# A recommendation tower on one core: two sets of PSUM banks, second gram behind the first, late ids by transfer

### Which function is being tuned?

```python
e = jnp.stack([tbl_0[ids[:, 0]], ..., tbl_25[ids[:, 25]]], axis=1)
combined = jnp.concatenate([dense_features[:, None, :], e], axis=1)       # 512 x 27 x 128
interactions = jnp.einsum('bnd,bmd->bnm', combined, combined)
z = jnp.concatenate([dense_features, interactions[:, _TRIU_I, _TRIU_J]], axis=1)
h = jnp.concatenate([z, dense_features], axis=1)                          # 512 x 607
h = jnp.maximum(h @ W_top1 + b_top1, 0.0)                                 # 512
h = jnp.maximum(h @ W_top2 + b_top2, 0.0)                                 # 256
y = h @ W_top3                                                            # 1
```

### What does the change do?

PSUM is divided into two sets of four banks. Gram 0 uses the first, grams 1 to 3 the second; turned rows and the first layer use the banks of the set that the gram of that time doesn't. Gram 1 runs right behind gram 0, first layers 0 and 1 run in a row behind both, and each gram is spread whole. The ids of the last two hot pairs are no longer spread by TensorE: a 16-bit copy is broadcast by a transfer behind chunk 7. The dense features arrive already turned. The low part of a chunk is made in two pieces, with a one-hot between. The low part of the first weights gets its own buffer and is made mostly in the hot phase. `feats` writes runs of four neighbours in `featT` where it wrote single elements 32 apart. The ScalarE copies of six hot tables for tile 0 come earlier.

```diff
+SPREAD_PAIRS = 3
+SPREAD_AFTER = 1
+IDS_AFTER = 7
+LOW_CUT = 2
-TURNS_IN = [{2: (2, 2), 4: (2, 3)}, {1: (3, 0), 3: (3, 1)}, {0: (3, 2), 4: (3, 3)}]
+TURNS_IN = [{}, {3: (2, 3)}, {1: (3, 2)}]
+TURN_H1_AFTER = 2
-W_EARLY = 4
+W_LOW_AFTER = {7: [0], 8: [1], 9: [2], 10: [3]}
+HOT_EARLY = 9
+def low_pieces(q):
+    ends = sorted({0, min(LOW_CUT, blocks_of(q)), blocks_of(q)})
+    return list(zip(ends, ends[1:]))
...
+        late_ids_all = sb("late_ids_all", [HOT_P, HOT - SPREAD, BATCH], INT16)
+        w_dots_lo = sb("w_dots_lo", [P, FULL, H1], FP32R)
...
-        turned = ps("turned", [P, 2, GROUP, P])
-        gram = ps("gram", [P, GRAM_BANKS, H1])
-        layer = ps("layer", [P, H1])
-        h1_turned = ps("h1_turned", [P, K2, P])
+        first_set = ps("first_set", [P, GRAM_BANKS, H1])
+        second_set = ps("second_set", [P, GRAM_BANKS, H1])
+        grams = [first_set, second_set, second_set, second_set]
+        def turned(t):
+            banks = second_set if t < 2 else first_set
+            return banks[:, 0:2, :].rearrange("p i (g b) -> p i g b", b=P)
+        layer = first_set[:, 2, :]
+        h1_turned = first_set[:, 3, :].rearrange("p (k b) -> p k b", b=P)
...
             for q in range(len(CHUNKS)):                                  # SyncE
                 load_hot(q)
                 if q == DENSE_AFTER:
-                    sp.dma_start(dense_rows[:, :, :], dense.rearrange("(p t) d -> p t d", t=TILES))...
+                    sp.dma_start(denseT[:, :, :], dense_cols.rearrange("d (t b) -> d t b", b=P))...
+                if q == IDS_AFTER:
+                    sp.dma_start(late_ids_all..., late_ids...broadcast_to([HOT_P, (HOT - SPREAD) * BATCH])...
...
                 hot(q)                                                    # TensorE
-                if q in SPREAD_AFTER:
-                    spread_ids(SPREAD_AFTER[q])
+                if q == SPREAD_AFTER:
+                    spread_ids(2)
                 if q == DENSE_AFTER:
-                    for t in range(TILES):
-                        last = nc.tensor.transpose(dense_turned_at[:, t, :], dense_rows[:, t, :], ident[:, :])
...
             dot_inputs(0)
             dot_banks(0, 0, GRAM_BANKS)
+            pe.wait_ge(hotT_ready, PAIRS)
+            dot_inputs(1)
+            dot_banks(1, 0, GRAM_BANKS)
+            pe.wait_ge(dots_vec, 1)
+            pe.wait_ge(dots_act, 1)
             turn(2, 0)
             turn(2, 1)
-            first_layer_dense(0)
-            dot_inputs(1)
-            dot_banks(1, 0, GRAM_BANKS // 2)
-            dot_banks(1, GRAM_BANKS // 2, GRAM_BANKS)
-            first_layer(0, dense_done=True)
+            first_layer(0)
+            turn(2, 2)
+            first_layer(1)
             dot_inputs(2)
-            dot_banks(2, 0, GRAM_BANKS // 2)
-            turn_h1(0)
-            dot_banks(2, GRAM_BANKS // 2, GRAM_BANKS)
-            first_layer(1)
+            dot_banks(2, 0, GRAM_BANKS)
             second_layer(0)
+            turn(3, 0)
+            turn(3, 1)
             first_layer(2)
             second_layer(1)
+            turn(3, 3)
             dot_inputs(3)
...
-            spread_banks(slice(0, GRAM_BANKS // 2), 1).then_inc(half_act, 1)   # ScalarE
-            spread_banks(slice(GRAM_BANKS // 2, GRAM_BANKS), 2).then_inc(dots_act, 1)
+            spread(0)
             dots_upper(0)
+            spread(1)
+            dots_upper(1)
             feats(2, 1)
...
-                hot_onehots(q, range(1))                                   # VectorE
-                hot_lower(q)
-                hot_onehots(q, range(1, vec_blocks(q)))
+                for n, (a, b) in enumerate(low_pieces(q)):
+                    hot_onehots(q, range(n, n + 1))
+                    hot_lower(q, a, b)
+                hot_onehots(q, range(len(low_pieces(q)), vec_blocks(q)))
...
-                nc.vector.tensor_copy(featT_by_feat[t % 2][:, at:at + GROUP], turned[:, 0, :, :])...
+                nc.vector.tensor_copy(featT[t % 2][:, :, at:at + GROUP], turned(t)[:, 0, :, :].rearrange("d g b -> d b g")...
...
+            spread(0)
             dots_lower(0)
+            spread(1)
+            feats(2, 0)
+            dots_lower(1)
+            h1_copy(0)
+            feats(2, 2)
             feats_again(2)
             dense_feat(2)
-            feats(2, 0)
-            spread(1)
-            feats(2, 2)
-            h1_copy(0)
-            dots_lower(1)
+            h1_copy(1)
             spread(2)
             dots_lower(2)
+            last_layer(0)
+            feats(3, 0)
```

More of the change, by code:

```diff
@@ L8 @@
 INT32 = mybir.dt.int32
+INT16 = mybir.dt.int16
 ALU = mybir.AluOpType
@@ L49 @@
 DENSE_AFTER = 2
-SPREAD_AFTER = {1: 2, 3: 3, 5: 4}
+SPREAD_PAIRS = 3
+SPREAD_AFTER = 1
+IDS_AFTER = 7
+SPREAD = sum(len(pair) for pair in HOT_PAIRS[:SPREAD_PAIRS])
+LOW_CUT = 2
 TURN_AFTER = {2: [(0, 0)], 3: [(0, 1)], 4: [(0, 2)], 5: [(0, 3)], 7: [(1, 0)], 8: [(1, 1)], 10: [(1, 2), (1, 3)]}
@@ L92, in used_to, with low_to @@
     return sum(blocks_of(i) for i in range(q)) + c
+def low_pieces(q):
+    ends = sorted({0, min(LOW_CUT, blocks_of(q)), blocks_of(q)})
+    return list(zip(ends, ends[1:]))
+def low_to(q, n=0):
+    return sum(len(low_pieces(i)) for i in range(q)) + n
 def vec_blocks(q):
@@ L133, in strip_rows, with build @@
     return out + [(u, v - 1, pair_row(u, v)) for v in range(1, LONE) for u in range(v)]
-def build(nc, ids, hot_ids, tables, dense, w1, w_strips, b1, w2, b2, w3, out):
+def build(nc, ids, hot_ids, late_ids, tables, dense_cols, w1, w_strips, b1, w2, b2, w3, out):
     ctx = ExitStack()
@@ L181, in build @@
         w_dots_hi = sb("w_dots_hi", [P, STEPS, H1], FP32R)
-        before = w_dots_hi[0:HOT, W_SPARE:STEPS, :].rearrange("p k n -> p (k n)")
+        before = w_dots_hi[0:SPREAD, W_SPARE:STEPS, :].rearrange("p k n -> p (k n)")
         hot_ids_row = before[:, 0:BATCH]
-        pick = before[:, BATCH:BATCH + HOT * HOT_P].rearrange("p (h q) -> p h q", q=HOT_P)
-        w_dots_lo = onehot[:, :, :, :].rearrange("p i h b -> p (i h b)")[:, 0:STEPS * H1].rearrange(
-            "p (k n) -> p k n", n=H1)
+        pick = before[:, BATCH:BATCH + SPREAD * HOT_P].rearrange("p (h q) -> p h q", q=HOT_P)
+        w_dots_lo = sb("w_dots_lo", [P, FULL, H1], FP32R)
         w_mid = sb("w_mid", [P, K2, H2])
@@ L200, in build @@
         y_all = sb("y_all", [P, TILES])
-        turned = ps("turned", [P, 2, GROUP, P])
-        gram = ps("gram", [P, GRAM_BANKS, H1])
-        layer = ps("layer", [P, H1])
-        h1_turned = ps("h1_turned", [P, K2, P])
[L206 to L212, removed]
+        first_set = ps("first_set", [P, GRAM_BANKS, H1])
[6 more added lines that the diff above has]
+        h1_turned = first_set[:, 3, :].rearrange("p (k b) -> p k b", b=P)
+        layer2 = first_set[:, 3, 0:H2]
+        hot_sum = [[second_set[:, 2, :], second_set[:, 3, :]], [first_set[:, 2, :], first_set[:, 3, :]]]
+        ids_spread = [first_set[0:HOT_P, 0:2, :], second_set[0:HOT_P, 0:2, :]]
         spare_y = sb("spare_y", [P, 1])
-        last_turned = [gram[:, k, 0:P] for k in range(K2)]
-        last_layer2 = layer[:, 0:H2]
+        last_halves = [first_set[:, h, 0:H1 // 2] for h in range(2)]
+        last_turned = [second_set[:, k, 0:P] for k in range(K2)]
+        last_layer2 = first_set[:, 2, 0:H2]
         ids_loaded = sem("ids_loaded")
@@ L221, in build @@
         ids_spread_done = sem("ids_spread_done")
-        ids_copied = [sem(f"ids_copied_{p}") for p in range(PAIRS)]
+        ids_copied = [sem(f"ids_copied_{p}") for p in range(SPREAD_PAIRS)]
+        late_ids_loaded = sem("late_ids_loaded")
         dense_loaded = sem("dense_loaded")
@@ L284, in build, with gram_block, dots_block, ids_there @@
         featT_by_feat = [f.rearrange("d b n -> d n b") for f in featT]
-        def gram_block(s, rows, slots, banks=slice(0, GRAM_BANKS)):
-            return gram[SLOT * s:SLOT * s + rows, banks, 0:PER_BANK * PAIR * FEATS].rearrange(
+        def gram_block(t, s, rows, slots):
+            return grams[t][SLOT * s:SLOT * s + rows, :, 0:PER_BANK * PAIR * FEATS].rearrange(
                 "n a (g v m) -> n v m a g", v=PAIR, m=FEATS)[:, s % PAIR, slots]
-        def dots_block(s, r, rows, steps, banks=slice(0, GRAM_BANKS)):
+        def dots_block(s, r, rows, steps):
             first = HALF * (s // PAIR)
             return dots[SLOT * r:SLOT * r + rows, 0:steps, first + s % PAIR:first + HALF:PAIR].rearrange(
-                "n k (a g) -> n k a g", a=GRAM_BANKS)[:, :, banks]
+                "n k (a g) -> n k a g", a=GRAM_BANKS)
+        def ids_there(engine, p):
+            if p < SPREAD_PAIRS:
+                engine.wait_ge(ids_copied[p], 2 if p == 0 else 1)
+            else:
+                engine.wait_ge(late_ids_loaded, 16)
+        def ids_of(p):
+            at, end = slot(HOT_PAIRS[p][0]), slot(HOT_PAIRS[p][-1]) + 1
+            if p < SPREAD_PAIRS:
+                return hot_ids_all[:, at:end, :]
```

(127 more changed lines are left out.)

55 lines of the change are left out of this document (19 added, 36 removed).

### What did one profiled run look like?

One profiled execution on the slowest core, in us unless ns is written; L12 is line 12 of the kernel. 1 busy time (PEld: TensorE's weight loads), 2 busy tenths in 40 slices (PEclk: granted clock), 3 DMA queues, 4 the chain that ended last, 5 costly groups with the idle time before them and its releaser, 6 DMA issues.

```text
span 118.0 us, 2457 instructions
## 1 busy us (share of the span) xinstructions
PE 106.7 (90%) x937; PEld 85.4 (72%) x937; DVE 88.0 (75%) x171; ACT 81.7 (69%) x151; POOL 71.5 (61%) x72
## 2 busy tenths in 40 slices
PE   4999989999999999999997894959997999998971
PEld 3777767688778788885896782849885888986840
DVE  5589469969985999899998989990789505088421
ACT  4457799999975993699795989963789070386110
POOL 2877777878777787778777777767777400000000
PEclk9999999999999999999999999999999999999999
DMA  1689999999999999211122111212212200000000
GB/s 37 191 242 246 237 246 264 249 256 238 248 242 304 245 280 272 68 44 44 44 56 61 45 50 51 60 44 64 53 44 63 54 0 0 8 0 0 0 0 1
DMA packets 7963, 13.72 MB, mean 116 GB/s; under 512 B 2632, under 2 KB 4150, under 8 KB 7952
## 3 DMA queue, kind: packets, MB, share of 16 engines
q1 hardware_dynamic: 5904, 9.37, 31.7%
q0 software_dynamic: 2048, 4.20, 13.8%
HBM read 13.56 MB, written 0.00 MB: 115 GB/s over the span
## 4 chain that ended last, share of the span: by engine, by line
PE 60%; DVE 19%; SPq 6%; DMA 5%; issue 4%; ACT 4%; DVEq 0%; ACTq 0%
PE gram L434 10%; PE gram L395 8%; PE gram L390 8%; DVE dots L787 7%; DMA hot_rows<-in_tbl 5%; SPq L310 5%; PE turned L412 4%; PE layer L395 3%; PE h_turned L395 3%; PE layer L390 3%; PE h_turned L390 3%; DVE hot_lo L747 2%; PE layer L463 2%; PE layer L460 2%; PE layer L465 2%
## 5 line engine op out<-in xcount | busy, mean ns | idle before, releaser
L356 POOL DMA_INDIRECT rows<-in_tbl,ids_all x64 | 70.6, 1103 | 20.7 <-issue 19.2
L760 DVE TENSOR_SCALAR onehot<-hot_ids_all,row_no 125x1024 fp32r<-125x1024 f32 x41 | 28.6, 744 | 0.8 <-PE h_turned L395 0.7
L747 DVE TENSOR_TENSOR hot_lo<-hot_rows,hot_hi 125x1280 fp32r<-125x1280 f32 (+2 forms) x11 | 14.5, 1315 | 5.3 <-ACT hot_hi L595 5.3
L787 DVE COPY dots<-gram 32x160 f32<-32x160 f32 (+3 forms) x40 | 11.6, 290 | 8.0 <-PE gram L434 7.4
L595 ACT CAST hot_hi<-hot_rows 125x1280 fp32r<-125x1280 f32 (+2 forms) x11 | 12.6, 1142 | 3.3 <-DMA hot_rows<-in_tbl 3.3
L637 ACT COPY dots<-gram 32x160 f32<-32x160 f32 (+3 forms) x40 | 10.9, 274 | 3.6 <-PE gram L434 3.1
L412 PE MATMUL turned<-ident,rows 128*128 128x128 f32 x64 | 9.7, 276 | 2.4 <-DVE feat_even L775 1.8
L412 PEld LDWEIGHTS turned<-ident,rows 128*128 128x128 f32 x64 | 7.5, 140 | 5.1 <-issue 2.6
L390 PE MATMUL gram<-onehot,hot_hi 125*128 125x512 f32 x34 | 11.0, 404 | 0.0
L395 PE MATMUL gram<-onehot,hot_lo 125*128 125x512 f32 x34 | 10.6, 394 | 0.3 <-DVE hot_lo L747 0.3
L390 PE MATMUL layer<-onehot,hot_hi 125*128 125x512 f32 x24 | 10.5, 436 | 0.0
(11 more groups left out here) (123 smaller groups left out, 208.8 us busy)
## 6 DMA issues: line engine op xcount, KB each, us to landing
hot_rows<-in_tbl SPq DMA_DIRECT2D x16, 280.0 KB
w_dots<-in_w_strips SPq DMA_DIRECT2D x3, 512.0 KB, 9.5
rows<-in_tbl,ids_all POOLq DMA_INDIRECT x64, 2.6
hot_rows<-in_tbl SPq DMA_DIRECT2D x4, 168.0 KB
hot_rows<-in_tbl SPq DMA_DIRECT2D x16, 32.5 KB
w_dense<-in_W_top SPq DMA_DIRECT2D x2, 256.0 KB, 9.8
w_mid<-in_W_top SPq DMA_DIRECT2D x1, 512.0 KB, 11.9
dense_rows<-in_r_dense_features SPq DMA_DIRECT2D x1, 256.0 KB, 4.9
```

The source lines that it names most:

```text
L356: pool.indirect_dma_start(rows[:, n % ROW_SLOTS, i, :], None, tables[f], bass.IndirectOffsetOnAxis(ap=ids_all[:, t, f:f + 1], axis=0)).the ...
L747: nc.vector.tensor_sub(hot_lo[q % 2][:, 0:pair, 0:blocks_of(q), :], hot_rows[0:HOT_P, q % RING, 0:pair, 0:blocks_of(q), :], hot_hi[q % 2][ ...
L760: nc.vector.tensor_scalar(onehot[0:HOT_P, n % ONES, 0:pair], hot_ids_all[:, first:first + pair, :], row_no[:, LAYOUTS.index(BLOCKS[p]), a ...
L787: last = nc.vector.tensor_copy(dots_block(s, r, SLOT, steps_of(r), banks), gram_block(s, SLOT, slice(LONE + r, FEATS, QUAD), banks))
```

### What were the times without the change?

| what | value |
|---|---|
| time, median of three runs | 120.61 us (120.31 to 120.78) |
| profiled execution, its own time | 119.76 us |
| span of the profiled execution | 118.0 us |
| TensorE busy | 106.7 us, 90% |
| VectorE busy | 88.0 us, 75% |
| ScalarE busy | 81.7 us, 69% |
| GpSimd busy | 71.5 us, 61% |
| granted TensorE clock | 9 tenths or more of full speed in all 40 slices |

### What happened to the run time?

The edit cost 8.6% of the run time.

The changed kernel takes 130.95 us (130.45 to 131.41, four runs) beside 120.69 us for the kernel before: a ratio of 1.086, 95% interval 1.080 to 1.092. The profiled execution took 130.7 us, with a span of 128.9 us beside 118.0 us. Gram 0 starts at 68.0 us, 59.3 us before; from there to the end it is 60.9 us, 58.7 us before. So of the 10.9 us between the two spans 8.7 us are lost ahead of gram 0, and 2.2 us behind it.

The account below looks back on a forecast made before the run. TensorE was taken to bound the kernel, busy 106.7 of 118.0 us. From 120.6 us, 1.0 us for work taken off it and 0.7 us net in the middle gave 118.9 us, range 117.4 to 120.6 us.

Parts of the forecast that it names:

- the first term of the sum: TensorE: dense transposes and spreading two pairs of ids taken off, about 1.8 us together, of which 1.0 us counted as gain.
- VectorE takes the gain back: Hot phase: VectorE also makes low parts of the weights, so only 1.0 us of the 1.8 us comes through.
- VectorE's added work: In the slower case, about 3 us more work for VectorE, which then sets the pace of the hot phase.
- The middle: Grams and first layers: much of 3.7 us of TensorE waits goes, new waits come; net gain 0.7 us.
- a wait of about 2 us for a turn in first layer 2: Behind its first step, a turn for which VectorE must first finish a spread, a split and a last layer.
- of about 1.2 us ahead of gram 3: The last turn stands directly before gram 3, which waits about 1.2 us for the copy of it.
- The cap: GpSimd's gathers hold gram 3 to hardly before 96.5 us; no more than about 2.3 us won ahead of it.
- The gather at 92.04 us: GpSimd's gathers before the change: the one issued at 92.04 us was called the last but one, under the cap.
- The rival: Hot phase and middle: VectorE sets the pace, new waits cost what old ones did; about 121.3 us; slower given 0.13.

### Why was the prediction wrong?

**Main cause.** Forecast was 118.9 us; measured were 130.95 us. The step that failed is the first term of the sum, 1.0 us gained by taking work off TensorE. It counted what the ids of two pairs cost TensorE (0.71 us a pair) and gave the transfer that replaces them no price. Half a megabyte sent to 125 partitions in one transfer made the first weights behind it in the queue land 17.8 us after issue (median of their three transfers; 16.7 us for the first), not 9.5 us. ScalarE waited 8.27 us for them ahead of the high part of chunk 7, TensorE stopped for 6.25 us, and then ran more than five microseconds at half clock, which cost another 2.7 us (seven steps of some 0.39 us too much). These 8.9 us are, within 0.2 us, the 8.7 us by which gram 0 came late. It is shown by leaving all else alone: with the same bytes sent to 112 and to 13 partitions, gram 0 started at 60.5 us instead of 68.0 us and the kernel took 123.1 us (120.3 to 125.7). The kernel before, with nothing but this transfer added, went from 120.25 to 125.9 us in one piece and to 120.6 us in two. Counted by one profile each, the 10.9 us between the spans before and after are 7.4 us for the shape of the transfer, 1.3 us more ahead of gram 0, 0.8 us won behind it at full clock, and 2.9 us lost there where the clock fell.

**Why the shape matters.** That the weights wait longer while DMA moves 250 GB/s on the whole fits a few engines with more to do than the others. The records don't name the engines, but they count packets: added to the kernel before, one transfer brings 125 packets of 4096 bytes and 5 of 4 bytes, two transfers the same 125 and 29 of 4 bytes. Read as one closing packet from each engine that takes part, that is five engines for 125 partitions, and 16 and 13 for 112 and 13. The Trainium skill (DMA: Bandwidth & Descriptors, section "Why a DMA increments its semaphore by 16 and not by 1") says that a transfer is spread over the largest number of engines up to 16 that divides the outer dimension of both its sides: for 125 partitions that is five, an estimate from the page. The trace agrees, by the 5 packets of 4 bytes. What that costs is an estimate from the trace: 102 KB to each of five engines at a sixteenth of 250 GB/s would hold them 6.6 us, the same bytes in two pieces about 2.1 us. Between one piece and two the weights landed 6.3 us apart in the changed kernel (17.8 and 11.5 us) and 3.3 us apart in the kernel before (14.8 and 11.5 us), so the 4.5 us between the two estimates have the right size and no more. The hot rows of this kernel have always been sent to 112 and 13 partitions; the diff shows that the new transfer was not, and the prediction read over it.

**The waiting engine was off the path.** ScalarE seemed free in the hot phase, but the weights were rounded in front of work that TensorE needs. With the ids as changed, the rounding two chunks later and the weights' low parts one chunk later, the high part of chunk 7 was made at 33.4 us instead of 42.6 us and gram 0 started at 59.6 us, although the weights took 16.7 us.

**VectorE takes the gain back.** This was said, but 1.0 us of gain was left in the sum. With the late transfer split, gram 0 started 1.3 us later than before, with waits for one-hots (0.9 and 0.3 us) and for gathers (0.4 us twice) in front of it. With the ids back on TensorE it was 1.6 us later, with waits for one-hots of 0.8 us and twice 0.3 us. So this term was a loss even without the transfer. VectorE's added work was put at about 3 us; its busy time up to gram 0 rose by 1.5 us (50.5 to 52.0 us, with the transfer split). Which part of it costs the time was not tried apart. One profile points at when the weights are split: with that moved later, gram 0 came only 0.3 us after the kernel before.

**The middle.** Forecast was a net gain of 0.7 us, with a wait of about 2 us for a turn in first layer 2 and of about 1.2 us ahead of gram 3. The waits came as forecast, 2.27 and 0.99 us; a third, of 1.27 us for VectorE's copy ahead of first layer 1, was not named. At full clock (the transfer split, one execution) the way from gram 0 to the end took 58.0 us beside 58.7 us before: the size was right. Not foreseen was that the waits lower the clock: in the changed kernel it stood at a mean of 0.57 and 0.63 in two stretches behind them, and the same way took 60.9 us. With the transfer split and needless products in these waits the clock stayed at a mean of 0.994 or more in all ten executions and the way took 57.9 us, but those products win no time over the kernel before: the median was 121.4 us beside 120.25 us.

**The cap**, gram 3 hardly before 96.5 us because GpSimd issues the last gathers late, was never reached: the last was issued at 88.7 us, and gram 3 started at 110 us (99.6 us with the transfer split). The gather at 92.04 us that was taken for the last but one is the last in the trace of the kernel before.

**The rival**, VectorE setting the pace and new waits eating the gain, was put at 121.3 us. With the transfer split the kernel took 120.3 to 125.7 us, median 123.1 us; the named way to the slower side had neither the transfer nor the clock in it.

### What carries over to other kernels?

Work moved from a busy engine to a transfer is not free: price the transfer by its shape, its place in the queue and who stands behind it. Look at the partition count: here one transfer to 125 partitions cost the kernel before 5.3 us more than two, to 112 and 13. An in-order engine that waits for something not yet needed holds what is needed. And a wait can cost more than its length: behind the stop of 6.25 us the lower clock cost another 2.7 us.

### What did the hardware show that was not expected?

- One transfer of 500 KB to 125 partitions made later ones of its queue land late: the weights after 17.8 us in the changed kernel and 14.8 us in the kernel before, in two pieces of 112 and 13 partitions after 11.5 to 12.5 us, without it after 7.3 to 9.5 us. The gathers of another queue took 4.5 us (median) beside 2.6 us before; but they took 3.4 us without the transfer and 3.5 and 4.6 us in the two runs of the changed kernel that sent it in two pieces, so what of it is the transfer's is not shown.
- After a stop of 6.25 us TensorE's granted clock was 0.50 for some 5.5 us of work. After waits of 1.3 to 2.3 us in the middle it fell in some executions and not in others; after one of 1.8 us in the profile of the kernel before it stayed full. The times of the kernel with the split transfer spread from 120.3 to 125.7 us, and by 3.3 us still where the clock was kept full.
- One-hots made from 16-bit ids took 760 ns, from 32-bit ones 756 ns: the type cost nothing.
- The copies of turned rows by VectorE went from about 1.1 us to 0.69 us when they wrote runs of four neighbours instead of single elements 32 apart (and read the turned rows in the order that fits).
